# A graph layer on one Trainium2 core: the f32 products moved into one run, edge one-hots compared in f16 and widened by ScalarE, one gathered block fewer

## The chip, the cores and the metric

The kernel runs on one core of one Trainium2 chip. The metric is the device time of one execution in microseconds (us); lower is better. Engines are named as in the profile: PE is TensorE (PEld its weight loads), DVE is VectorE, ACT is ScalarE, POOL is GpSimd, and SP is SyncE, which here only issues transfers.

## What is computed

A layer of a graph network on 6250 nodes of 96 values, with 206250 edges that are sorted by destination:

```python
h = maximum(layernorm(x, axis=-1), 0)
m = h[src] + edge_attr
aggr = segment_sum(m, dst, num_segments=6250)
hidden = relu(aggr @ W1 + b1)            # 96 -> 192
out = x + (1.0 + eps[0]) * h + hidden @ W2 + b2
```

Everything is f32 at the kernel's border; src and dst are int32.

## The kernel before

**Tiles.** The nodes are 49 tiles of 128. A block is one such tile of destinations. There are two kinds. The 44 main blocks (`NM`) sum h[src] by matrix products with an adjacency built on the chip. The last 5 blocks (`GATHERED`) get h[src] by indirect transfers that POOL issues (40 for each block, L473) and that add rows of h from memory to the edge rows in place. Each gathered block rides on a main block of `ATTACHED`, whose loop step does its edge product too.

**A main block** has 64 tiles of keys. DVE makes two f16 one-hots for 16 tiles at a time (`chunk`, four a block: `z` and then `lo_hot`, both at L540). PE multiplies them in groups of eight, called octets (`octet`, L925), into one of two halves of `oct_ps`. ACT copies each octet from PSUM into the adjacency tile `adj` as f16 (`read_octet`, L806). When all eight octets of a block are read, PE multiplies `adj` with the 49 tiles of `hl` (h in two f16 parts), the slots (`sum_slots`, L937). These are spread over the eight steps of the next block by `SLOTS_AFTER = (10, 2, 0, 6, 10, 8, 0, 13)`, and before the first ten PE waits until octet 7 of the block before is read.

**Edges.** The edge rows (4 groups of 128x10 rows, 480 KB each) are summed by an f32 product with an f32 one-hot `hot`, 128x1280, that DVE compares (`edge_hots`: `relative` at L662, `compare` at L668). PE does it after octet 2 (`sum_edges`, L931, 80 matmuls). There are three `hot` buffers: two for main blocks by parity and one for gathered blocks.

**The dense part** of block b runs in the loop step of b+2. ACT copies the sums to `agg` (L812), PE turns them (`turn_both`, L942 and L943) after octet 1, ACT copies the result (L818), PE makes the hidden values (`hidden`, L950) after octet 3, ACT applies Relu (L822), PE projects (`project`, L955) after octet 6, and DVE adds the residual (`finish`, L691) at the end of its step. All three products use one PSUM bank, `mlp_ps`; so the turn of a block also waits until DVE has read the projection of the block before. The keys of every second block are turned (`turn_keys`, L919 and L920) and copied by ACT (L794).

**Order.** Each engine runs its own instruction list in the order written, and waits on semaphores. Inside `for b` and `for o` the order of PE and ACT is that of the text. Octet o waits until octet o-2 is read by ACT. DVE's chunk c of block b waits for octet 2c+1 of block b-1.

**The preparation.** Keys are packed and written to memory, a histogram gives block borders, ACT makes h in 49 activations (L834) after two square roots (L829), the second behind the 24 activations of the first part and the f16 copy (L837). POOL subtracts neighbours of dst (L454), and adds b2 to all of x in two operations (L459). DVE takes the minimum of the differences (L654), makes the low parts of `hl` (L570), and the residual (L649), all ahead of its block 1. SP loads block 0, the first gathered block, then blocks 1 and 2.

Of the kernel before, what the change touches and what calls it, by code (L numbers as in the profile page):

```python
# [5 lines left out]
F32 = mybir.dt.float32  # L6
# [32 lines left out]
KEYS_AFTER = 16  # L39


def build(nc, x, src, dst, edge, w1, b1, w2, b2, eps, out):
# [15 lines left out]
    assert ZW % 2 == 0 and NT <= SPREAD and len(ATTACHED) == GATHERED and not any(a % 2 for a in ATTACHED) and ATTACHED[-1] <= NM  # L58
# [11 lines left out]
    OUT_AT = 3 * P  # L70

    with ExitStack() as ctx:
# [27 lines left out]
        hot = [sb(f"hot{k}", [P, GROUPS * GT, GROUP]) for k in range(3)]  # L100
        rel = [sb(f"rel{k}", [P, GROUPS, GT]) for k in range(3)]
# [10 lines left out]
        steps = scratch[1][0:DP + 1, 0:DW]  # L112
        S_lo = scratch[1][:, DW:2 * DW]
        early = hot[2][:, :, :].rearrange("p t w -> p (t w)")
# [52 lines left out]
        w2_sb = sb("w2_sb", [C, H, C])  # L167
        b1_sb = sb("b1_sb", [C, H])
        b2_sb = sb("b2_sb", [P, C])
# [3 lines left out]
        hid = sb("hid", [C, H, P])  # L173
# [3 lines left out]
        gather_hid = sb("gather_hid", [C, H, P])  # L177
# [49 lines left out]
        bias_added = sem("bias_added")  # L227
# [11 lines left out]
        hot_ready = sem("hot_ready")  # L239
        edges_done = sem("edges_done")  # L240
# [59 lines left out]

        def edge_rows(b):
            return gathered[1] if b == 1 else edges[b % TURN]
# [4 lines left out]
        def _(sp):  # L307
# [16 lines left out]
            sp.dma_start(w2_sb[:, :, :], w2.rearrange("(j k) c -> k j c", k=C)).then_inc(w_in, 16)  # L324
            sp.dma_start(b2_sb[:, :], b2.partition_broadcast(P)).then_inc(w_in, 16)
# [9 lines left out]
            def load_gathered(j):  # L335
                k = j % 2
# [28 lines left out]
            sp.wait_ge(res_ready, 2)  # L365
            sp.wait_ge(h_stored, 32)
            load(2)
            for b in range(TURN, NM):
                sp.wait_ge(edges_done, b - TURN + 1)
                load(b)  # L370
                if b == TURN + 1:
                    load_gathered(1)
# [53 lines left out]
        def _(pool):  # L426
# [21 lines left out]

            pool.wait_ge(row_ready, 1)
# [3 lines left out]
            pool.wait_ge(words_ready, 1)  # L453
            nc.gpsimd.tensor_tensor(steps, D[0:DP + 1, 1:DW + 1], D[0:DP + 1, 0:DW], ALU.subtract).then_inc(steps_ready, 1)  # L454
            pool.wait_ge(w_in, 16 * 5)
            nc.gpsimd.tensor_scalar(eps_sb[:, :], eps_sb[:, :], 1.0, None, ALU.add).then_inc(eps_ready, 1)
            for k in range(2):
                pool.wait_ge(h_ready, k + 1)
                nc.gpsimd.tensor_tensor(x_sb[:, ROWS[k], :], x_sb[:, ROWS[k], :],  # L459
                                        b2_sb[:, :].rearrange("p (o c) -> p o c", o=1).broadcast_to([P, ROWS[k].stop - ROWS[k].start, C]),  # L460
                                        ALU.add).then_inc(bias_added, 1)
# [3 lines left out]
            for j in range(GATHERED):  # L465
                k = j % 2
# [51 lines left out]
        def _(v):  # L518
# [6 lines left out]

            nc.vector.memset(D[96:P, :], FAR).then_inc(d_clear, 1)
            nc.vector.memset(S[96:P, :], 0).then_inc(s_clear, 1)
            nc.vector.memset(x_sb[:, NT - 1, :], 0.0).then_inc(x_clear, 1)
            v.wait_ge(iotas, 7)
            nc.vector.tensor_copy(iota_w[:, :], iota_i[:, 0:GROUP])  # L530
# [90 lines left out]
            chain(moments(HALF, NT))  # L621
            variance(1)
            pick(0)
            normal(1)

# [20 lines left out]
            def residual(k):  # L646
                v.wait_ge(eps_ready, 1)
                v.wait_ge(bias_added, k + 1)
# [3 lines left out]
            def count_falls():  # L652
                v.wait_ge(steps_ready, 1)
                chain(nc.vector.tensor_reduce(falls[:, :], steps, AX_X, ALU.min))  # L654
                nc.vector.tensor_scalar(falls[:, :], falls[:, :], 0.0, None, ALU.is_lt).then_inc(falls_ready, 1)
# [37 lines left out]
            def gathered_hots(j):  # L693
                v.wait_ge(gather_ids_in[j % 2], (j // 2 + 1) * (16 * GROUPS))
                if j >= 1:
                    v.wait_ge(gather_summed, j)
                relative(gather_dst[j % 2], slice((NM + j) * GROUPS, (NM + j + 1) * GROUPS), 2, gather_rel, j + 1)
                compare(2).then_inc(gather_hot, 1)

            def finish_gathered(j):  # L700
# [3 lines left out]
                nc.vector.tensor_tensor(gather_ob[:, :], x_sb[:, NM + j, :], key_ps[:, OUT_AT:OUT_AT + C], ALU.add).then_inc(gather_out_ready, 1)  # L704

            for b in range(NM):
                if b == 1:
                    count_falls()
                    low_part(0)
                    residual(0)  # L710
                    low_part(1)
                    residual(1)
                v.wait_ge(key_read, b // 2 + 1)
                edge_hots(b)
                if attached(b) is not None:
                    gathered_hots(attached(b))
                chunk(b, 0)
                if attached(b - 2) is not None:
                    finish_gathered(attached(b - 2))
# [4 lines left out]
                for c in range(1, CHUNKS):  # L724
# [363 lines left out]
```

## Time and profile before

| | us |
|---|---|
| median of 3 runs | 577.51 (574.16 to 578.41) |
| the profiled execution, its own time | 574.16 |
| its span, first to last instruction | 572.2 |

The mean granted clock of TensorE over the span is 0.983. The span is what the rows below divide up; the profiled execution's time is 1.96 us more than its span. Times in a timeline count from the span's start.

### The profile page before, as it was taken

How to read it: one execution, taken by the hardware profiler on the slowest of the kernel's cores; microseconds unless marked ns; L12 is line 12 of the kernel's file. 1: busy time of each engine (PE TensorE's matmuls, PEld its weight loads, DVE VectorE, ACT ScalarE, POOL GpSimd, SP SyncE). 2: the span in 40 equal slices, each digit the busy share in tenths (PEclk: the TensorE clock that was granted, in tenths of full speed). 3: DMA queues.
4: the chain of work that ended last, by engine and by line, in shares of the span. 5: the costliest groups of instructions: out<-in, count | busy, mean ns of one | idle time of the engine just before them, and what ended most of it. 6: DMA issues, size and time to landing. Idle time of an engine off the chain costs nothing.

```text
span 572.2 us, 23079 instructions
## 1 busy us (share of the span) xinstructions
PE 495.8 (87%) x9577; PEld 473.0 (83%) x9577; DVE 501.2 (88%) x641; ACT 383.3 (67%) x626; POOL 421.6 (74%) x241
## 2 busy tenths in 40 slices
PE   0303387999999999999999999999999999999995
PEld 0203286999998999998999998899999989999995
DVE  7959979799998899999799999889999997999950
ACT  1378355578776776776677777567767766777771
POOL 1254188888888888888888888888888888888500
PEclk9999789899999999999999999999999999999999
DMA  7784799988887699998699979879988887798200
GB/s 204 246 268 118 201 279 297 301 217 199 234 224 198 173 284 268 253 224 225 175 258 262 283 193 250 215 202 275 264 227 216 217 224 181 190 236 230 26 10 14
DMA packets 105537, 122.46 MB, mean 214 GB/s; under 512 B 77622, under 2 KB 79254, under 8 KB 105300
## 3 DMA queue, kind: packets, MB, share of 16 engines
q1 hardware_dynamic: 75572, 108.20, 61.4%
q0 software_dynamic: 29856, 12.73, 18.5%
q8 instruction: 78, 1.28, 0.9%
q14 instruction: 31, 0.25, 0.1%
HBM read 114.41 MB, written 6.48 MB: 211 GB/s over the span
## 4 chain that ended last, share of the span: by engine, by line
PE 63%; DVE 23%; issue 5%; ACT 3%; SPq 3%; DMA 2%; DVEq 0%; ACTq 0%
PE agg_ps L937 21%; PE oct_ps L925 16%; PE agg_ps L931 13%; DVE lo_hot L540 10%; DVE z L540 7%; PE mlp_ps L950 3%; PE mlp_ps L942 3%; PE mlp_ps L955 2%; DMA h_rows<-edges 2%; PE mlp_ps L943 2%; ACT adj L806 1%; DVE hot L547 1%; SPq L333 1%; SPq L331 1%; DVE hot L668 1%
## 5 line engine op out<-in xcount | busy, mean ns | idle before, releaser
L473 POOL DMA_INDIRECT gathered_edges<-h_rows,gather_src x200 | 376.7, 1884 | 73.5 <-issue 60.7
L806 ACT ACTIVATE adj<-oct_ps 128x784 f16<-128x784 f32 x352 | 304.8, 869 | 138.4 <-PE oct_ps L925 132.3
L937 PE MATMUL agg_ps<-hl,adj 128*128 128x192 f16 x2156 | 222.1, 246 | 0.8 <-issue 0.8
L925 PE MATMUL oct_ps<-z,lo_hot 128*128 128x98 f16 x2816 | 187.6, 209 | 31.6 <-DVE lo_hot L540 22.4
L540 DVE TENSOR_TENSOR lo_hot<-iota_z,key 128x2048 f16<-128x2048 f16 x176 | 214.2, 1217 | 0.0
L540 DVE TENSOR_TENSOR z<-z_marks,key 128x1568 f16<-128x1568 f16 x176 | 171.8, 976 | 27.2 <-PE oct_ps L925 24.2
L925 PEld LDWEIGHTS oct_ps<-z,lo_hot 128*128 128x128 f16 x2816 | 159.0, 99 | 40.0 <-issue 22.3
L937 PEld LDWEIGHTS agg_ps<-hl,adj 128*128 128x128 f16 x2156 | 178.0, 98 | 2.6 <-issue 1.3
L931 PE MATMUL agg_ps<-edges,hot 128*32 128x96 f32 x3440 | 83.4, 253 | 0.3 <-issue 0.3
L931 PEld LDWEIGHTS agg_ps<-edges,hot 128*32 128x32 f32 x3440 | 73.8, 113 | 5.0 <-issue 0.8
L668 DVE TENSOR_TENSOR hot<-iota_w,rel 128x1280 f32<-128x1280 f32 x49 | 73.1, 1493 | 1.7
L441 POOL DMA_INDIRECT win<-packed_keys,row_i x22 | 28.4, 1292 | 27.6 <-DMA packed_keys<-adj 21.2
L955 PE MATMUL mlp_ps<-w_sb,hid 96*128 96x96 f32 x176 | 28.5, 284 | 0.3 <-ACT hid L822 0.3
L822 ACT ACTIVATE hid<-mlp_ps,b_sb 96x128 f32<-96x128 f32 x88 | 26.6, 354 | 3.1 <-PE mlp_ps L950 3.1
L950 PE MATMUL mlp_ps<-aggT,w_sb 96*96 96x128 f32 x176 | 28.2, 283 | 0.4 <-ACT aggT L818 0.4
L942 PE MATMUL mlp_ps<-ident,agg 128*96 128x128 f32 x88 | 19.1, 300 | 10.0 <-DVE ob L691 9.6
L812 ACT ACTIVATE agg<-agg_ps 128x192 f32<-128x192 f32 x44 | 14.6, 331 | 14.6 <-PE agg_ps L937 14.6
L955 PEld LDWEIGHTS mlp_ps<-w_sb,hid 96*128 96x128 f32 x176 | 23.1, 191 | 0.5 <-ACT hid L822 0.5
L942 PEld LDWEIGHTS mlp_ps<-ident,agg 128*96 128x96 f32 x88 | 10.9, 164 | 14.3 <-issue 10.7
L459 POOL TENSOR_TENSOR x_sb<-x_sb,b_sb 128x2304 f32<-128x2304 f32 (+1 forms) x2 | 10.9, 5468 | 14.6 <-ACT edges L834 14.6
L950 PEld LDWEIGHTS mlp_ps<-aggT,w_sb 96*96 96x96 f32 x176 | 20.6, 164 | 0.7 <-ACT aggT L818 0.6
L834 ACT ACTIVATE edges<-x_sb,shift,rstd 128x96 f32<-128x96 f32 x49 | 17.9, 454 | 4.4 <-DVE shift L564 4.4
(122 smaller groups left out, 222.2 us busy)
## 6 DMA issues: line engine op xcount, KB each, us to landing
edges<-in_edge_attr SPq DMA_DIRECT2D x172, 480.0 KB
gathered_edges<-in_edge_attr SPq DMA_DIRECT2D x24, 480.0 KB
gathered_edges<-h_rows,gather_src POOLq DMA_INDIRECT x200
dst<-in_dst SPq DMA_DIRECT2D x176, 5.0 KB
out<-ob SPq DMA_DIRECT2D x44, 48.0 KB
packed_keys<-adj SPq DMA_DIRECT2D x1, 1632.0 KB, 6.3
h_rows<-edges SPq DMA_DIRECT2D x1, 1200.0 KB, 9.2
h_rows<-edges SPq DMA_DIRECT2D x1, 1152.0 KB, 8.4
```

Of the source, the lines that this page charges most:

```text
L441: nc.gpsimd.indirect_dma_start(out=to[:, :, :].rearrange("p e two -> p (e two)"), out_offset=None, in_=keys_dram, in_offset=bass.IndirectO ...
L473: nc.gpsimd.indirect_dma_start(out=gathered[k][:, g, t, :], out_offset=None, in_=h_dram, in_offset=bass.IndirectOffsetOnAxis(ap=gather_src ...
L540: return nc.vector.tensor_tensor(out.rearrange("p t (w two) -> p t w two", two=2), marks[0:out.shape[0], 0:width].rearrange("p (o w two) - ...
L668: return nc.vector.tensor_tensor(hot[buf][:, :, :], iota_w[:, :].rearrange("p (o w) -> p o w", o=1).broadcast_to([P, GROUPS * GT, GROUP]), ...
L806: return nc.scalar.activation(adj[k][:, :, 2 * OCT * o:2 * OCT * (o + 1)].rearrange("p h (t q) -> p t h q", q=2), oct_ps[:, o % 2, :].rear ...
L822: last = nc.scalar.activation(to[:, j, :], bank[0:C, P * (1 + j):P * (2 + j)], ACT.Relu, bias=b1_sb[:, j:j + 1])
L925: last = nc.tensor.matmul(oct_ps[:, o % 2, P * t:P * t + ZW], lo_hot[o // 2][:, at, :], z[o // 2][:, at, :], start=True, stop=True)
L931: last = nc.tensor.matmul(sums[GROUP * g:GROUP * (g + 1), :], hots[:, g * GT + t, :], rows[:, g, t, :], start=fresh and t == 0, stop=False ...
L937: last = nc.tensor.matmul(agg_ps[buf][:, 0:2 * C], adj[buf][:, h, :], hl[:, h, :], start=False, stop=(h == NT - 1), skip_group_check=True)
L942: nc.tensor.matmul(mlp_ps[0:C, 0:P], agg[:, 0:C], ident[:, :], start=True, stop=False)
L950: last = nc.tensor.matmul(bank[0:C, P * (1 + j):P * (2 + j)], w1_sb[:, j, :], turned_sums[:, :], start=True, stop=True)
L955: last = nc.tensor.matmul(bank[:, OUT_AT:OUT_AT + C], hidden_values[:, j, :], w2_sb[:, j, :], start=(j == 0), stop=(j == H - 1))
```

## The change

1. **One run of f32 products.** After octet 2 PE does, in this order: the turn of keys, the turn of a gathered block's sums, the turn of block b-2, the edge product, the gathered edge product, the hidden products (gathered, then b-2), the projections (gathered, then b-3). Before, they stood after octets 1, 2, 3, 5, 6 and 7. Turn and hidden values now use `key_ps`, the projection `mlp_ps`; the turn no longer waits for DVE's addition. b2 enters as a 97th row of W2 with a row of ones in `hid`. `finish` is one step later (b-4), after chunk 1.
2. **Edge one-hots.** DVE compares in f16 (`hot16`, `rel16`); ACT copies the f16 tile to the f32 tile `hot[0]`, 128x1280, after it has read octet 6 and before it reads octet 7. Main blocks have one f32 buffer where they had two.
3. **Four gathered blocks** in place of five, attached to blocks 14, 24, 34, 42, so there are 45 main blocks and none is attached behind the loop; windows of keys are fetched after every 7th indirect transfer in place of every 9th. The loop ends with NM, and the rest is an explicit tail.
4. **Preparation.** The subtraction on POOL comes first; ACT sums the falls with one Relu that accumulates, where DVE took a minimum. The second square root stands after 18 of the 24 activations. DVE scales the second part of h with 25 operations, and ACT applies one Relu to it. POOL's additions of b2 go. DVE does the low part of each half and the two residuals at separate places (before and inside block 1, after block 1, after block 2). SP loads block 1 ahead of the first rows of h, block 2 behind them; the first gathered load comes in the step of block 4.

```diff
+RELU_AFTER = 4
+HOTS_AFTER = 6
-GATHERED = 5
-ATTACHED = (10, 18, 26, 36, 44)
-FETCH_EVERY = 9
+GATHERED = 4
+ATTACHED = (14, 24, 34, 42)
+TAIL_CUTS = (8, 18, 34)
+FETCH_EVERY = 7
...
@@ SP
             load(0)
-            sp.wait_ge(steps_ready, 1)
-            load_gathered(0)
+            load(1)
             sp.wait_ge(h_ready, 1)
...
-            sp.wait_ge(falls_ready, 1)
-            load(1)
+            sp.wait_ge(steps_ready, 1)
+            load(2)
...
                 sp.wait_ge(edges_done, b - TURN + 1)
+                if b == TURN + 1:
+                    load_gathered(0)
+                    sp.wait_ge(res_ready, 2)
+                    sp.wait_ge(h_stored, 32)
                 load(b)
...
@@ DVE
+            pick(0)
             variance(1)
-            pick(0)
             normal(1)
+            v.wait_ge(norm_ready, 2)
+            for t in range(HALF, NT):
+                last = nc.vector.tensor_scalar(h_sb[:, t, :], x_sb[:, t, :], rstd[:, t:t + 1], shift[:, t:t + 1], ALU.mult, ALU.add)
+            last.then_inc(scaled_ready, 1)
...
             def edge_hots(b):
                 v.wait_ge(ids_in[b % TURN], (b // TURN + 1) * (16 * GROUPS))
-                if b >= 2:
-                    v.wait_ge(edges_done, b - 1)
-                relative(dst_sb[b % TURN], slice(b * GROUPS, (b + 1) * GROUPS), b % 2, rel_ready, b + 1)
-                compare(b % 2).then_inc(hot_ready, 1)
+                if b >= 1:
+                    v.wait_ge(hot_ready, b)
+                nc.vector.tensor_tensor(rel16[:, :, :, :],
...
+                one_hots(hot16[:, :, :], rel16[:, :, :, :].rearrange("p g t two -> p (g t) two"), iota_z, GROUPS * GT, GROUP).then_inc(narrow_ready, 1)
...
@@ ACT
+            def next_hots(b):
+                act.wait_ge(narrow_ready, b + 1)
+                if b >= 1:
+                    act.wait_ge(edges_done, b)
+                nc.scalar.activation(hot[0][:, :, :], hot16[:, :, :], ACT.Copy).then_inc(hot_ready, 1)
...
+                    if o == HOTS_AFTER and b + 1 < NM:
+                        next_hots(b + 1)
...
@@ PE
+                    octet(o).then_inc(oct_done, 1)
+                    if o == EDGES_AFTER:
...
+                        if b >= 2:
+                            next_turn(b - 2)
                         pe.wait_ge(hot_ready, b + 1)
                         pe.wait_ge(edges_in[b % TURN], (b // TURN + 1) * (16 * GROUPS))
+                        sum_edges(edge_rows(b), hot[0], agg_ps[b % 2][:, 0:C], True).then_inc(edges_done, 1)
...
                         if b >= 2:
+                            next_hidden(b - 2)
...
+                        if b >= 3:
+                            next_project(b - 3)
+                    if b >= 1 and SLOTS_AFTER[o]:
                         if o == SLOTS_FIRST:
                             pe.wait_ge(oct_read, b * OCTS)
...
+            pe.wait_ge(oct_read, NM * OCTS)
+            sum_slots((NM - 1) % 2, 0, TAIL_CUTS[0])
+            next_turn(NM - 2)
+            sum_slots((NM - 1) % 2, TAIL_CUTS[0], TAIL_CUTS[1])
+            next_hidden(NM - 2)
+            next_project(NM - 3)
+            sum_slots((NM - 1) % 2, TAIL_CUTS[1], TAIL_CUTS[2])
+            next_project(NM - 2)
+            sum_slots((NM - 1) % 2, TAIL_CUTS[2], NT).then_inc(agg_done, 1)
+            next_turn(NM - 1)
+            next_hidden(NM - 1)
+            next_project(NM - 1)
```

## Rows read from the trace of the kernel before

**Rows 1.** The page: busy time of each engine, and PE's granted clock in 40 slices

```profile
PE 495.8 (87%) x9577; PEld 473.0 (83%) x9577; DVE 501.2 (88%) x641; ACT 383.3 (67%) x626; POOL 421.6 (74%) x241
...
PEclk9999789899999999999999999999999999999999
```

**Rows 2.** Timeline of PE in one block: start, length, work, count [idle before]

```profile
302.56 0.99 PE L937 MATMUL agg_ps<-hl,adj 128*128 128x192 f16 x10
303.38 0.53 PE L925 MATMUL oct_ps<-z,lo_hot 128*128 128x98 f16 x8
303.90 0.43 PE L942 MATMUL mlp_ps<-ident,agg 128*96 128x128 f32 x2
...
310.35 0.52 PE L925 MATMUL oct_ps<-z,lo_hot 128*128 128x98 f16 x8
310.71 0.65 PE L955 MATMUL mlp_ps<-w_sb,hid 96*128 96x96 f32 x4
311.19 0.53 PE L925 MATMUL oct_ps<-z,lo_hot 128*128 128x98 f16 x8
...
312.99 0.99 PE L937 MATMUL agg_ps<-hl,adj 128*128 128x192 f16 x10
...
323.67 0.99 PE L937 MATMUL agg_ps<-hl,adj 128*128 128x192 f16 x10
```

**Rows 3.** Timeline of ACT in the same block

```profile
303.94 0.87 ACT L806 ACTIVATE adj<-oct_ps 128x784 f16<-128x784 f32 x1 [0.33 <-issue]
...
307.37 0.87 ACT L806 ACTIVATE adj<-oct_ps 128x784 f16<-128x784 f32 x1 [1.21 <-PE oct_ps L925]
...
309.45 0.61 ACT L822 ACTIVATE hid<-mlp_ps,b_sb 96x128 f32<-96x128 f32 x2
309.95 2.67 ACT L806 ACTIVATE adj<-oct_ps 128x784 f16<-128x784 f32 x3
```

**Rows 4.** Timeline of ACT: four octet reads with nothing to wait for

```profile
59.87 3.14 ACT L806 ACTIVATE adj<-oct_ps 128x784 f16<-128x784 f32 x4
```

**Rows 5.** Groups of ACT instructions by shape: xcount | busy us, mean ns | idle before

```profile
L837 ACT ACTIVATE hl<-edges 128x2400 f16<-128x2400 f32 x1 | 2.2, 2202 | 0.0
L837 ACT ACTIVATE hl<-edges 128x2304 f16<-128x2304 f32 x1 | 2.1, 2123 | 0.0
```

**Rows 6.** Groups of DVE instructions by shape

```profile
L540 DVE TENSOR_TENSOR lo_hot<-iota_z,key 128x2048 f16<-128x2048 f16 x176 | 214.2, 1217 | 0.0
L540 DVE TENSOR_TENSOR z<-z_marks,key 128x1568 f16<-128x1568 f16 x176 | 171.8, 976 | 27.2 <-PE oct_ps L925 24.2 <-issue 2.5
L668 DVE TENSOR_TENSOR hot<-iota_w,rel 128x1280 f32<-128x1280 f32 x49 | 73.1, 1493 | 1.7
...
L570 DVE SCALAR_TENSOR_TENSOR hl<-edges,hl 128x2304 f16<-128x2304 f32 x1 | 5.7, 5692 | 0.0
...
L570 DVE SCALAR_TENSOR_TENSOR hl<-edges,hl 128x2400 f16<-128x2400 f32 x1 | 2.6, 2646 | 0.0
L649 DVE SCALAR_TENSOR_TENSOR x_sb<-edges,eps_sb,x_sb 128x2304 f32<-128x2304 f32 x1 | 2.6, 2605 | 0.0
```

**Rows 7.** Timeline of the preparation and the first blocks: ACT, DVE, PE

```profile
25.88 5.84 ACT L834 ACTIVATE edges<-x_sb,shift,rstd 128x96 f32<-128x96 f32 x16 [1.51 <-DVE shift L564]
...
25.76 4.08 DVE L547 BATCH_NORM_STATS2 hot<-x_sb 128x6 f32<-128x96 f32 x25
...
38.45 0.32 DVE L563 RECIPROCAL rstd<-rstd 128x25 f32<-128x25 f32 x1 [6.60 <-ACT rstd L829]
...
45.12 1.47 PE L925 MATMUL oct_ps<-z,lo_hot 128*128 128x98 f16 x16 [12.46 <-DVE lo_hot L540]
...
99.73 0.71 PE L942 MATMUL mlp_ps<-ident,agg 128*96 128x128 f32 x2 [3.97 <-DVE ob L691]
...
111.62 0.99 PE L937 MATMUL agg_ps<-hl,adj 128*128 128x192 f16 x10
```

**Rows 8.** Timeline of PE around attached block 10

```profile
178.43 0.43 PE L942 MATMUL mlp_ps<-ident,agg 128*96 128x128 f32 x2 [1.28 <-DVE ob L691]
...
181.45 1.89 PE L931 MATMUL agg_ps<-gathered_edges,hot 128*32 128x96 f32 x80
```

**Rows 9.** Timeline of PE: the last slots of the kernel

```profile
562.58 1.24 PE L937 MATMUL agg_ps<-hl,adj 128*128 128x192 f16 x13
```

More of the change, by code:

```diff
@@ L57, in build @@
     assert SLOT_CUTS[OCTS] == NT
-    assert ZW % 2 == 0 and NT <= SPREAD and len(ATTACHED) == GATHERED and not any(a % 2 for a in ATTACHED) and ATTACHED[-1] <= NM
+    assert ZW % 2 == 0 and NT <= SPREAD and len(ATTACHED) == GATHERED and not any(a % 2 for a in ATTACHED) and ATTACHED[-1] <= NM - 3
     DP = 126
@@ L299, in attached, with gathered_buffer @@
             return ATTACHED.index(b) if b in ATTACHED else None
+        def gathered_buffer(j):
+            return (j + 1) % 2
         def edge_rows(b):
-            return gathered[1] if b == 1 else edges[b % TURN]
+            return gathered[b % 2] if b in (1, 2) else edges[b % TURN]
         block = ctx.enter_context(nc.Block())
@@ L716, in _ @@
                     gathered_hots(attached(b))
+                if b == 0:
+                    v.wait_ge(falls_ready, 1)
                 chunk(b, 0)
[L718 to L719 removed]
                 if b == 1:
@@ L826, in _, with deviation, high_part @@
             nc.scalar.activation(packed[:, :, 1].bitcast(F32), S_lo, ACT.Copy).then_inc(lows_ready, 1)
-            for k in range(2):
+            act.wait_ge(falls_clear, 1)
+            act.wait_ge(steps_ready, 1)
+            nc.scalar.activation(steps.bitcast(F32), steps, ACT.Relu, scale=-1.0, accum_out=falls[:, 0:1]).then_inc(falls_ready, 1)
+            def deviation(k):
                 act.wait_ge(var_ready, k + 1)
                 nc.scalar.activation(rstd[:, ROWS[k]], stat[:, 2, ROWS[k]], ACT.Sqrt).then_inc(std_ready, 1)
-                act.wait_ge(norm_ready, k + 1)
-                for t in range(ROWS[k].start, ROWS[k].stop):
-                    if t == KEYS_AFTER:
-                        next_keys(0)
-                    last = nc.scalar.activation(h_sb[:, t, :], x_sb[:, t, :], ACT.Relu, bias=shift[:, t:t + 1], scale=rstd[:, t:t + 1])
-                last.then_inc(h_ready, 1)
+            def high_part(k):
@@ L836, in _ @@
                 act.wait_ge(h_ready, k + 1)
                 nc.scalar.activation(hl[:, ROWS[k], 0:C], h_sb[:, ROWS[k], :], ACT.Copy, scale=SCALE).then_inc(high_ready, 1)
-            act.wait_ge(w_in, 16 * 5)
-            for b in range(NM + 2):
+            deviation(0)
+            act.wait_ge(norm_ready, 1)
+            for t in range(HALF):
+                if t == KEYS_AFTER:
+                    next_keys(0)
+                if t == SQRT_AFTER:
+                    deviation(1)
+                last = nc.scalar.activation(h_sb[:, t, :], x_sb[:, t, :], ACT.Relu, bias=shift[:, t:t + 1], scale=rstd[:, t:t + 1])
@@ new lines, in _ @@
+                    if o == EDGES_AFTER:
+                        if b >= 2:
+                            act.wait_ge(aggT_done, b - 1)
+                        if b % 2 == 0 and b // 2 + 1 < MPAIRS:
+                            next_keys(b // 2 + 1)
+                        if behind is not None:
+                            act.wait_ge(gather_aggT_done, behind + 1)
+                            take_turned(gather_aggT, 0).then_inc(gather_aggT_ready, 1)
+                        if b >= 2:
+                            next_turned(b - 2)
@@ L869, in _ @@
+            for n in range(NM - 2, NM):
+                next_sums(n)
+                next_turned(n)
+                next_relu(n)
             act.wait_ge(need_ready, 1)
@@ L966, in _, with next_turn, next_hidden, output_free @@
             pe.wait_ge(w_in, 16 * 5)
-            for b in range(NM + 2):
+            def next_turn(n):
+                pe.wait_ge(sums_ready, n + 1)
+                if n >= 1:
+                    pe.wait_ge(hid_ready, n)
+                turn_both().then_inc(aggT_done, 1)
+            def next_hidden(n):
+                pe.wait_ge(aggT_ready, n + 1)
+                hidden(aggT, TURN_AT).then_inc(hid_done, 1)
+            def output_free(n):
+                if n >= 1:
+                    pe.wait_ge(out_ready, n)
+                else:
+                    pe.wait_ge(keep_ready, 1)
@@ new lines, in _ @@
+                        if here is not None:
+                            k = gathered_buffer(here)
+                            pe.wait_ge(gather_hot, here + 1)
+                            pe.wait_ge(gather_done[k], (here // 2 + 1) * (16 * GROUPS * GT))
+                            if here >= 1:
+                                pe.wait_ge(gather_agg_read, here)
+                            sum_edges(gathered[k], hot[1], agg_ps[b % 2][:, 2 * C:3 * C], False).then_inc(gather_summed, 1)
+                        if b % 2 == 0 and b // 2 + 1 < MPAIRS:
+                            pe.wait_ge(key_read, b // 2 + 2)
@@ new lines, in _ @@
+                        if behind is not None:
+                            pe.wait_ge(aggT_ready, b - 1)
+                            pe.wait_ge(gather_aggT_ready, behind + 1)
+                            hidden(gather_aggT, 0).then_inc(gather_hid_done, 1)
+                        if b >= 2:
+                            next_hidden(b - 2)
+                        if attached(b - 2) is not None:
+                            output_free(b - 3)
+                            project(gather_hid, GATHERED_OUT_AT).then_inc(gather_out_done, 1)
```

265 lines of the change are left out of this document (125 added, 140 removed).

## The prediction

> **What bounds the kernel now.** I read the page first. PE and DVE are both busy 87 to 88% of the span, ACT 67% [rows 1]; an average does not say which of them ends a block, so I went to the timelines. A block runs from the start of its first ten slots to the next such start: 302.56 to 312.99, 10.43 us, and with a key turn 312.99 to 323.67, 10.68 us [rows 2]; mean 10.56. PE has almost no hole in it. The one that shows is the turn at 303.90: the octet ahead of it starts at 303.38 and an octet takes 0.36 us where the next thing is free to start (310.35 to 310.71), so 0.16 us is wait. In some blocks it is larger, 1.28 us ahead of attached block 10, for DVE's addition [rows 8]. PE bounds the steady part, with DVE close behind.
>
> The third view is ACT in the same block [rows 3]. The reader should see where its slack lies. It is idle 1.21 us during the edge product, and from octet 4 on it has none: the Relu pair at 309.45 is followed at 309.95 by three reads that end at 312.62, and PE needs the last of them at 312.99. The slack in front of the slots is 0.37 us. ACT's 33% of idle time is elsewhere.
>
> The fourth view is the start [rows 7]: PE's first octet is at 45.12, since the reciprocal at 38.45 waited 6.60 us for the second square root; the slots of block 3 (done in step 4) start at 111.62.
>
> **The change in a steady block.** I take the parts in PE's order, and call S the start of the first ten slots.
>
> From S to octet 6: 310.35 - 302.56 = 7.79 us before. The turn's wait goes (-0.16: other bank, and the Relu it now waits for is a step old). The projection moves in from behind octet 6: 311.19 - 310.71 = 0.48, of which I take 0.04 as the price of a change to f32 that one run saves (bounds 0 and 0.16, the difference between four f32 matmuls there and one octet's 0.36, rounded up; it moves a block by at most 0.12). Turn, edges and hidden values keep their length. That gives 7.79 - 0.16 + 0.44 = 8.07 us.
>
> From octet 6 to the next S by PE alone: 312.99 - 310.35 = 2.64, less the projection 0.48, is 2.16. Octet 7 would then start at 310.71, but needs read 5, which ended at 309.95 + 0.87 = 310.82: +0.11, so 2.27. The block would take 10.34. The one run alone is thus worth only 0.09 us a block: the projection had covered a read.
>
> From octet 6 to the next S by ACT: a read starts 0.56 us after its octet (303.38 to 303.94 [rows 2, 3]). Reads without waits follow each other in (3.14 - 0.87)/3 = 0.76 us [rows 4]. Then comes the new copy, and only then read 7, which takes 0.87. So 0.56 + 0.76 + copy + 0.87 = 2.19 + copy.
>
> The copy: no ACT row has 1280 elements from SBUF in f16. The nearest are the copies to `hl`: 2202 and 2123 ns for 2400 and 2304 elements, so 0.823 ns an element, and 2123 - 1024 x 0.823 = 1280 ns for 1280 [rows 5]; a follower starts 0.11 us before the end (0.87 against 0.76), so 1.17 us. Bounds: below, half of it, 0.6, if two-byte input went at twice the rate; above 1.5, DVE's row for the same output (1493 ns [rows 6]). I take 1.17, as the rows are of the same engine and operation. The Trainium skill, "ScalarE: Activation LUTs", section "What ACT_TABLE_LOAD costs", says that ScalarE takes the same time per element for fp32 and bf16; by it the copy is at 1.17 and the lower bound falls away. No row here has a 16-bit source.
>
> So octet 6 to S is 2.19 + 1.17 = 3.36 us, 1.09 more than PE needs. The block takes 8.07 + 3.36 = 11.43 us, with keys 0.25 more, 11.68; mean 11.56 against 10.56. **The wait moves to the first ten slots, for ACT, about 1.1 us in each block.** Behind PE's waiting instruction stand all slots, octet 1 and the rest; nothing else can go ahead.
>
> DVE's compare: two f16 rows give 1217 and 976 ns for 2048 and 1568 elements, 0.50 ns an element, so 0.83 for 1280 against 1.49 [rows 6]. The 0.66 us saved is off the path: DVE only gets more idle time. If ACT did not bind, PE at 10.34 would still lie above DVE's load, so the gain is nothing either way.
>
> **Attached blocks.** A second edge product is 1.8 us [rows 8]; a turn, hidden values and projection some 1.0; the Relu pair of the gathered block delays read 6 by 0.3. I take 3.1 us each, bounds 2.8 and 4.5. Four make 12.4. POOL, whose work no engine waits for before block 14, starts to gather about when it did (the load it needs is issued once block 1's edges are summed, near 60 us), has the longer blocks, and stays ahead: nothing.
>
> **The start.** The activations of ACT follow in 5.84/16 = 0.365 us [rows 7]; the square root after 18 is at 32.5, so DVE's shift is done at 33.3. Then 25 scalings, not in the trace; nearest is the statistics row of the same size, 4.08/25 = 0.163 us each [rows 7]: 37.4 (bounds 0.1 and 0.25 each, 36 to 39.6). Rel and compare 1.0, the first chunk 2.0: octet 0 at 40.4, 4.7 us earlier. From 38.4 DVE has, up to chunk 0 of block 3: three blocks of chunks (3 x 8.1), picks 0.4, two low parts and two residuals at 2.6 (10.4; the 5.69 us of the first low part stood beside POOL's addition, which goes [rows 6]), three compares at 1.0, a wait of 1.3 for the count of falls (it stands behind PE's block 0, which ACT's reads and its first copies pace; an estimate from the reads' 0.76, bounds 0 and 4), and the chunk, 2.0: 41.4, so 79.8. DVE bounds this part. The Trainium skill, "SBUF — State Buffer", section "Who interferes with whom", says that a DVE instruction with two SBUF inputs contends with a GpSimd one that reads SBUF; without it I would keep 5.69, and the end would be 3 us later.
> In PE's block 2, octet 0 waits for DVE until 79.8 less what DVE does after that chunk (chunk 0, compare, residual, three chunks and a pick: 2.0 + 1.0 + 2.6 + 6.3), 67.9, and part of the block runs at a low clock, as after the idle 3.97 us at 99.73 (the eighth slice of the clock shows 8 [rows 1, 7]); I allow 2.5 us. S of step 3: 68.3 + 8.07 - 0.44 (no projection yet) + 0.25 + 2.5 + 3.36 = 82.0; S of step 4: 93.5, against 111.62. **The start gains 18 us** (bounds 10 and 22).
>
> **What costs nothing.** ACT's Relu over the differences is done before its first square root, in time in which it waited; POOL's subtraction likewise ends before the keys are stored, and its fetches, now behind it, wait for that transfer anyway. If either were late, octet 0 would be late by the same. The loads: SP issues blocks 1 and 2 earlier than before, 2 MB each; block 3 needs only block 0's edges summed, and block 4 the second residual, some 15 us before PE wants it at 95. The move of the addition to a later step frees PE from DVE; a wait there would show as a hole at the projection.
>
> **The sum.** From step 4 to step 44: 20 x 11.43 + 20 x 11.68 = 462.2, attached 12.4: S of step 44 at 568.1. Octet 6 at +8.07, its last read +2.19 (no copy follows): 578.4. 49 slots at 0.082 us ((303.38 - 302.56)/10) are 4.0, f32 work among them 1.9, the last matmul's end 0.2: 584.5. From the end of the slots to the end of the span took 572.2 - 563.82 = 8.4 [rows 9]: 592.9. The profiled execution's own time is 1.96 above its span: 594.9. It lay 3.35 us under the median of the runs (574.16 to 577.51), so by the same share the median is 598.
>
> **Rivals.**
> *The copy is hidden* (the other side). For it: ACT has 33% idle [rows 1], and DVE, close to PE, gets 0.66 us a block back. If PE does not wait for ACT, blocks take 10.34 and 10.59, 1.09 less in each of 41: 598 - 45 = 553. It decides once what stands between reads 6 and 7 costs under 0.1 us. Against it: the 1.21 us of idle is at the edge product, and the slack before the slots is 0.37 [rows 3].
> *The copy at half price*, 0.6: 0.57 less in 41 blocks, 575. For it, only the lack of a 16-bit row.
> *The start gives half*: a load or the ids of block 4, issued only after the second residual (79.8 - 2.0 - 1.0 = 76.8), arrive late, or the 25 scalings are slow. 598 + 9 = 607. For it: these loads are 2 MB behind each other.
> *The clock falls* at each wait of 1.1 us. After the 3.97 us idle it did, after 1.28 us at 178 its slice stayed at 9 [rows 1, 8]. If a quarter of each block's 10.34 us of work ran at half speed: 41 x 2.6 = 107 more, about 705.
>
> **How the numbers follow.** Forecast 0.68 (own range 588 to 609), hidden 0.13, half price 0.06, half start 0.09, clock 0.04. The range 574 to 612 takes in all but the hidden copy and the clock. About 1% is what a measurement of this kernel tells from no change (572 to 583 is the same): faster 0.14, same 0.08, slower 0.78.
>
> **What would show it.** Right: in the timeline the ACT copy (128x1280) near 1.28 us between reads 6 and 7; PE's slots x10 with some 1.0 us of idle put down to ACT `adj`; blocks of 11.4 and 11.7 us; DVE busy share down; octet 0 near 40 us. Wrong: blocks near 10.4 (copy hidden or cheap), S of step 4 past 100 us, or granted clock below 0.95 after 120 us.

## The result and the profile after

| | before | after |
|---|---|---|
| median, us (range) | 577.09 (574.14 to 583.69) | 597.09 (594.79 to 597.81) |
| profiled span, us | 572.2 | 594.0 |
| mean granted clock | 0.983 | 0.990 |

The time is 1.0339 of that before, 95% interval 1.0308 to 1.0371: 3.4% slower. The prediction said 598 us.

The page of the kernel after, parts 1, 2 and 4, which answers to [rows 1]:

```profile
PE 504.9 (85%) x9695; PEld 474.2 (80%) x9695; DVE 477.9 (80%) x676; ACT 415.8 (70%) x658; POOL 334.5 (56%) x200
...
PEclk9998899999999999999999999999999999999998
...
PE 59%; ACT 18%; DVE 9%; issue 8%; DMA 2%; SPq 2%; ACTq 0%; DVEq 0%
```

No engine is busier than 85%. Busy shares alone would not say what bounds this kernel. The chain that ended last says more: 18% of it is ACT, nearly half of that the new copy (`ACT hot L886` 8%). So ACT is on the path although it is busy only 70% of the span. The timeline of PE over two blocks (start, duration, engine, line, operation, tiles, count, and in brackets the idle time ahead and who ended it) shows where; compare [rows 2]:

```profile
304.75 0.53 PE L978 MATMUL oct_ps<-z,lo_hot 128*128 128x98 f16 x8
306.15 1.00 PE L990 MATMUL agg_ps<-hl,adj 128*128 128x192 f16 x10 [0.87 <-ACT adj L818]
...
310.96 0.58 PE L1008 MATMUL mlp_ps<-w_sb,hid 97*128 97x96 f32 x4
...
314.44 1.06 PE L978 MATMUL oct_ps<-z,lo_hot 128*128 128x98 f16 x16
315.34 1.23 PE L990 MATMUL agg_ps<-hl,adj 128*128 128x192 f16 x13
316.41 0.53 PE L978 MATMUL oct_ps<-z,lo_hot 128*128 128x98 f16 x8
317.80 1.00 PE L990 MATMUL agg_ps<-hl,adj 128*128 128x192 f16 x10 [0.86 <-ACT adj L818]
...
329.24 1.00 PE L990 MATMUL agg_ps<-hl,adj 128*128 128x192 f16 x10 [0.86 <-ACT adj L818]
```

Octets 6 and 7 stand together at 314.44. The octet at 316.41 is octet 0 of the next block, which goes ahead of the slots. An octet takes 0.36 us where the next thing is free, and yet the slots start 1.39 us after it. They wait for read 7, that of the block just ended. The timeline of ACT in the same stretch says what kept it; compare [rows 3]:

```profile
313.56 0.60 ACT L834 ACTIVATE hid<-key_ps,b_sb 96x128 f32<-96x128 f32 x2
314.05 1.82 ACT L818 ACTIVATE adj<-oct_ps 128x784 f16<-128x784 f32 x2
315.75 1.26 ACT L886 ACTIVATE hot<-hot 128x1280 f32<-128x1280 f16 x1
316.90 0.84 ACT L818 ACTIVATE adj<-oct_ps 128x784 f16<-128x784 f32 x1
```

ACT has no pause from the Relu on. The copy stands between read 6 and read 7, and read 7 starts at 316.90. Octet 7 has long been done by then: the 13 slots behind it start at 315.34. From slots to slots a block takes 317.80 - 306.15 = 11.65 us with a key turn and 329.24 - 317.80 = 11.44 without, against 10.68 and 10.43 [rows 2]. The view of waits (what waits, for whom: total us, times, longest) has the same for the whole run:

```profile
PE agg_ps L990 <- ACT adj L818: 34.9, 43, 0.9
```

Two rows of the page's costliest groups, of DVE's compare and ACT's copy (busy us, mean ns of one, then idle ahead), show what the change bought and what it paid:

```profile
L886 ACT ACTIVATE hot<-hot 128x1280 f32<-128x1280 f16 x45 | 56.7, 1259 | 1.5 <-DVE hot L551 1.5
L551 DVE TENSOR_TENSOR hot<-iota_z,rel 128x1280 f16<-128x1280 f16 x45 | 37.1, 825 | 1.6
```

DVE's compare fell from 1493 ns [rows 6] to 825, DVE's busy time from 88% to 80%. No block became shorter by it.

### The profile page after: what moved, and what is told of

The parts are those of the page before. It is cut to its first block, busy times and chain, and to the rows that moved or that the text cites. A ratio compares the mean times of both kernels' runs of the same rounds, so it can differ in the third digit from the quotient of the medians.

```text
span 594.0 us, 23529 instructions
## 1 busy us (share of the span) xinstructions
PE 504.9 (85%) x9695; PEld 474.2 (80%) x9695; DVE 477.9 (80%) x676; ACT 415.8 (70%) x658; POOL 334.5 (56%) x200
## 4 chain that ended last, share of the span: by engine, by line
PE 59%; ACT 18%; DVE 9%; issue 8%; DMA 2%; SPq 2%; ACTq 0%; DVEq 0%
PE agg_ps L990 20%; PE oct_ps L978 14%; PE agg_ps L984 13%; ACT adj L818 8%; ACT hot L886 8%; PE key_ps L1003 5%; PE mlp_ps L1008 3%; DVE lo_hot L551 2%; PE key_ps L995 2%; DVE z L551 2%; PE key_ps L996 2%; DMA gathered_edges<-in_src 1%; ACT edges L858 1%; DVE edges L638 1%; ACT hid L834 1%
## 5 line engine op out<-in xcount | busy, mean ns | idle before, releaser
L481 POOL DMA_INDIRECT gathered_edges<-h_rows,gather_src x160 | 293.6, 1835 | 96.1 <-issue 48.5
L886 ACT ACTIVATE hot<-hot 128x1280 f32<-128x1280 f16 x45 | 56.7, 1259 | 1.5 <-DVE hot L551 1.5
L551 DVE TENSOR_TENSOR hot<-iota_z,rel 128x1280 f16<-128x1280 f16 x45 | 37.1, 825 | 1.6
L1003 PE MATMUL key_ps<-aggT,w_sb 96*96 96x128 f32 x180 | 30.1, 290 | 0.7 <-ACT aggT L830 0.4
L834 ACT ACTIVATE hid<-key_ps,b_sb 96x128 f32<-96x128 f32 x90 | 27.2, 355 | 2.2 <-PE mlp_ps L1008 1.5
L1008 PE MATMUL mlp_ps<-w_sb,hid 97*128 97x96 f32 (+1 forms) x180 | 26.7, 270 | 0.7 <-ACT hid L834 0.7
L1003 PEld LDWEIGHTS key_ps<-aggT,w_sb 96*96 96x96 f32 x180 | 20.9, 162 | 6.6 <-ACT aggT L830 0.6
L1008 PEld LDWEIGHTS mlp_ps<-w_sb,hid 97*128 97x128 f32 (+1 forms) x180 | 23.7, 192 | 0.9 <-ACT hid L834 0.9
L705 DVE TENSOR_TENSOR ob<-x_sb,mlp_ps 128x96 f32<-128x96 f32 x45 | 11.2, 248 | 16.4 <-PE mlp_ps L1008 16.4
L995 PE MATMUL key_ps<-ident,agg 128*96 128x128 f32 x90 | 18.2, 285 | 0.4 <-ACT agg L824 0.4
L996 PE MATMUL key_ps<-ident,agg 128*96 128x128 f32 x90 | 17.2, 273 | 0.0
```

Source lines behind the costliest of these rows:

```text
L481: nc.gpsimd.indirect_dma_start(out=gathered[k][:, g, t, :], out_offset=None, in_=h_dram, in_offset=bass.IndirectOffsetOnAxis(ap=gather_src ...
L551: return nc.vector.tensor_tensor(out.rearrange("p t (w two) -> p t w two", two=2), marks[0:out.shape[0], 0:width].rearrange("p (o w two) - ...
L834: last = nc.scalar.activation(to[0:C, j, :], key_ps[0:C, at + P * j:at + P * (j + 1)], ACT.Relu, bias=b1_sb[:, j:j + 1])
L886: nc.scalar.activation(hot[0][:, :, :], hot16[:, :, :], ACT.Copy).then_inc(hot_ready, 1)
L995: nc.tensor.matmul(key_ps[0:C, TURN_AT:TURN_AT + P], agg[:, 0:C], ident[:, :], start=True, stop=False)
L1003: last = nc.tensor.matmul(key_ps[0:C, at + P * j:at + P * (j + 1)], w1_sb[:, j, :], turned_sums[:, :], start=True, stop=True)
```

## The experiments

The theory: ACT's copy lies on the path between read 6 and read 7 and costs each block about 1.05 us, and the rest of the change is a gain, most of it at the start. The rivals: the longer blocks come from the new order of PE's f32 products; or from the clock, which falls at each wait; or the copy would be hidden in another place. Ratios are to the kernel before, timed beside each kernel on the same chip, with their 95% intervals.

### One part undone: DVE makes the one-hots in f32 again

```diff
@@ the kernel after, DVE edge_hots
-                nc.vector.tensor_tensor(rel16[:, :, :, :], ..., ALU.subtract).then_inc(rel_ready, 1)
-                one_hots(hot16[:, :, :], ..., iota_z, GROUPS * GT, GROUP).then_inc(narrow_ready, 1)
+                relative(dst_sb[b % TURN], slice(b * GROUPS, (b + 1) * GROUPS), b % 2, rel_ready, b + 1)
+                compare(b % 2).then_inc(hot_ready, 1)
@@ ACT
-                    if o == HOTS_AFTER and b + 1 < NM:
-                        next_hots(b + 1)
```

> The changed kernel with its part 2 undone: VectorE compares the edge one-hots in f32 again (three f32 buffers), ScalarE copies nothing. If the copy between reads 6 and 7 is the cause: blocks of 10.34 us (10.59 with keys), PE's slots x10 with no idle for ACT, 1.09 us less in each of 41 blocks, so 597 - 45 = 552 us, ratio to before 0.957. If instead the one run of f32 products costs by itself (rival): blocks stay above 11 us and the time near 590. If VectorE's longer compare (1.49 against 0.82 us) binds in its place: blocks of 10.6 or more and 560 or more.

Measured: 560.8 us, ratio 0.971 (0.9658 to 0.9763). PE's timeline has no wait at the slots (304.12 is octet 0, as 316.41 above):

```profile
304.12 0.53 PE L962 MATMUL oct_ps<-z,lo_hot 128*128 128x98 f16 x8
304.49 0.99 PE L974 MATMUL agg_ps<-hl,adj 128*128 128x192 f16 x10
...
314.88 0.99 PE L974 MATMUL agg_ps<-hl,adj 128*128 128x192 f16 x10
```

The block takes 10.39 us, 1.05 less than after, with PE's new order kept. So the order is not what makes blocks longer, and the part with the f16 one-hots costs 597.1 - 560.8 = 36 us. Without it the change is 2.9% faster than before. This run takes out three things together: the copy, the f16 compare and the single f32 buffer. The compare became shorter by the change. The single buffer held nobody up in the kernel after: ahead of the copy ACT waited 1.5 us in the whole run, and that for DVE (row L886 above). What is left is the copy, and the runs below that move it and double it bear this out.

Where did it miss its 552? 41 blocks at 1.05 would be 43 us, and 36 came. The traces put about 4 us of the difference up to step 8, where blocks took 11.1 to 13.57 us in place of 10.39 and 10.59. Another 2 us lie in the attached blocks (3.2 to 3.7 us extra, against 2.9 to 3.2 after) and 2 in three blocks between steps 19 and 23; these I did not trace. The longest of the waits at the start, in PE's timeline and then in DVE's:

```profile
119.32 0.54 PE L962 MATMUL oct_ps<-z,lo_hot 128*128 128x98 f16 x8 [3.05 <-DVE lo_hot L548]
```

```profile
115.52 0.20 DVE L669 TENSOR_TENSOR rel<-dst,gbase 128x40 f32<-128x40 int32 x1 [4.62 <-issue]
```

What DVE needs there is the ids of block 6, whose load stands on SP behind the load of the second gathered block; that this order is the reason is tested further down. DVE's chunks, and PE behind them, came later. The kernel after wants these loads later, and its blocks there show no such wait.

The gain that is left lies at the start. The slots of step 4 start at 95.02, where they stood at 111.62 before: 16.6 us. From there to the end of the span it is 465.6 us against 460.6 before, with one main block more. No run undoes part 4 alone, so which of its pieces brought how much is not shown.

### Part 2 alone, in the kernel before

```diff
@@ the kernel before, DVE edge_hots: as in the kernel after; one f32 buffer for main blocks
@@ ACT
+                    if o == 6 and b + 1 < NM:
+                        next_hots(b + 1)
```

> The kernel before with part 2 alone: f16 compare, ScalarE's copy after the read of octet 6, one f32 buffer. S to octet 6 is 7.63 us (the turn's wait goes, as VectorE is faster), octet 6 to S 0.56 + 0.76 + 1.17 + 0.87 = 3.36, the block 10.99 us against 10.43: 0.56 x 41 = 23 more, less about 3 for larger waits for VectorE that go: 597 us, ratio 1.035. If part 2 only hurts together with the one run: within 1% of 577.

Measured: 591.07 us, ratio 1.0249 (1.0196 to 1.0303). PE's slots:

```profile
142.56 1.00 PE L953 MATMUL agg_ps<-hl,adj 128*128 128x192 f16 x10 [0.54 <-ACT adj L813]
...
153.56 1.00 PE L953 MATMUL agg_ps<-hl,adj 128*128 128x192 f16 x10 [0.55 <-ACT adj L813]
...
164.79 1.00 PE L953 MATMUL agg_ps<-hl,adj 128*128 128x192 f16 x10 [0.55 <-ACT adj L813]
```

Blocks of 11.00 and 11.23: the 10.99 that the walk gave. From octet 6 to the slots it takes 3.34 us (142.56 - 139.22), as in the kernel after (3.36), since ACT's list there is the same. The block is 0.44 shorter because the projection stands inside this stretch, where ACT binds and it costs nothing, and not ahead of it. The total is 6 us lower than expected. The expectation had already taken off 3 us for waits for DVE that go, and these are seen: PE waits 1.02 us for DVE's addition in place of the 3.97 of [rows 7], and the slots of step 4 start 3.1 us earlier (108.50). Another 3 us or so went in the blocks behind, which in the kernel before are uneven. The rest I did not trace.

### The copy at another place

```diff
@@ the kernel after
-HOTS_AFTER = 6
+HOTS_AFTER = 7
```

> The changed kernel with the copy one place later, after octet 7 is read (HOTS_AFTER 7). By the theory PE no longer waits ahead of the slots, but the copy now stands in front of read 0 of the next block, which octet 2 needs: S to octet 2 takes 2.06 in place of 1.35 us, the block 8.07 + 2.27 + 0.71 = 11.05 us against 11.43, so 0.38 x 41 = 16 us less, 581 us. The wait should be at octet 2 for ACT. A rival under which the copy's place does not matter (only its load on ScalarE) gives 597.

Measured: 584.51 us, ratio 1.0146 (1.0089 to 1.0203). PE's timeline:

```profile
301.30 0.99 PE L990 MATMUL agg_ps<-hl,adj 128*128 128x192 f16 x10
...
303.37 0.52 PE L978 MATMUL oct_ps<-z,lo_hot 128*128 128x98 f16 x8 [0.55 <-ACT adj L818]
...
312.62 0.99 PE L990 MATMUL agg_ps<-hl,adj 128*128 128x192 f16 x10
```

The wait at the slots is gone and one of 0.55 stands ahead of octet 2, which needs read 0, now behind the copy. This block, with keys, takes 11.32; one without takes 11.1, where 11.05 was expected.

```diff
@@ the kernel after
-HOTS_AFTER = 6
+HOTS_AFTER = 3
```

> The changed kernel with the copy after the read of octet 3 (HOTS_AFTER 3), so that the wait is not in one place. Followed through: read 3 at S + 5.56, copy 6.32, read 4 7.49, Relu 8.25, reads 5, 6, 7 at 8.75, 9.51, 10.27, the last ends at 11.14; PE's octets 6, 7 and 0 then wait for reads 4, 5 and 6, and the next S is near 11.4. So blocks of 11.4 as in the changed kernel and 597 us, while the idle of PE stands at octets 6 and 7 in place of the slots. If only the slots' wait counted (rival), the copy would be hidden here: 553 to 565.

Measured: 599.27 us, ratio 1.0376 (1.0293 to 1.0459); blocks of 11.40 and 11.61. PE's timeline:

```profile
306.23 0.52 PE L978 MATMUL oct_ps<-z,lo_hot 128*128 128x98 f16 x8 [0.23 <-ACT adj L818]
...
307.36 0.53 PE L978 MATMUL oct_ps<-z,lo_hot 128*128 128x98 f16 x8 [0.61 <-ACT adj L818]
```

The wait is now split over octets 6 and 7; a third, expected at octet 0, does not show. Of the three places tried, two cost the same (1.0 us a block over the first experiment's 10.39), and one costs two thirds of that (0.7). None hides the copy, because from octet 3 to octet 0 ACT has as much to do as PE. Only the run of f32 products leaves it idle (2.15 us ahead of 311.94 in the kernel after), and there the copy can't go: it writes the one f32 buffer that the edge product is reading. With two f32 buffers it could stand in that gap, which is longer than the copy. That was not run, so it is not shown that a copy on ACT must cost time in this kernel; shown is that it does with one buffer, at three places.

### The copy twice

```diff
@@ the kernel after, ACT next_hots
+                nc.scalar.activation(again[:, :, :], hot16[:, :, :], ACT.Copy)
                 nc.scalar.activation(hot[0][:, :, :], hot16[:, :, :], ACT.Copy).then_inc(hot_ready, 1)
```

> The changed kernel with the copy made twice (the first into a spare f16 tile that nobody reads), so all outputs are computed. By the theory each block is longer by the copy's 1.17 us in full: blocks of 12.6 us, 44 x 1.17 = 51 more, 648 us. If something else holds the block (the order of f32 products, PE's own work), less than 25 more.

Measured: 673.71 us, ratio 1.1681 (1.162 to 1.1741). 45 copies at 1.16 are 52 us; 77 came. In PE's timeline some blocks are as expected, others not:

```profile
167.58 1.00 PE L992 MATMUL agg_ps<-hl,adj 128*128 128x192 f16 x10 [2.02 <-ACT adj L819]
168.42 0.53 PE L980 MATMUL oct_ps<-z,lo_hot 128*128 128x98 f16 x8
...
180.18 1.11 PE L992 MATMUL agg_ps<-hl,adj 128*128 128x192 f16 x10 [2.02 <-ACT adj L819]
181.08 0.86 PE L980 MATMUL oct_ps<-z,lo_hot 128*128 128x98 f16 x8
...
194.51 1.75 PE L992 MATMUL agg_ps<-hl,adj 128*128 128x192 f16 x10 [2.01 <-ACT adj L819]
```

The first block takes 180.18 - 167.58 = 12.60 us, the figure expected. The second has keys and would take 12.8; it takes 14.33, and the octet after its first slots lasts 0.86 us and not 0.53: PE runs at the lower of its two levels there. The table of windows (time, busy us and count of PE, PEld, DVE, ACT and POOL, granted clock, DMA share, GB/s) has the clock, first of the kernel after, then of this one:

```profile
300.00:400.00 100.00, 92.80 (x1813) 87.95 (x1811) 81.94 (x101) 74.45 (x119) 59.32 (x33) 1.00 0.80 214
```

```profile
300.00:400.00 100.00, 84.07 (x1543) 79.28 (x1540) 71.49 (x87) 72.51 (x108) 48.53 (x29) 0.93 0.65 172
```

So the rival of the clock is real, but not at this kernel's waits: 0.86 us in each block leave the clock at 1.00, and 2.0 us in each block don't. From step 3 on, 19 of this run's blocks have such a stretch, and each is some 1.5 to 1.6 us longer than 12.6 or, with keys, 12.8: about 30 us, enough for the 25 that the copies leave unexplained.

### What is left at the start

The next kernels stand on the first experiment. They load the second gathered block four steps later, to free the ids of block 6.

```diff
@@ the first experiment's kernel, SP
-                if b == TURN + 2:
+                if b == TURN + 6:
                     load_gathered(1)
```

> The kernel with VectorE's f32 one-hots (blocks of 10.4 us) and the second gathered load issued four steps later (block 9 in place of 5), behind the ids of block 6. In that kernel PE waited 3.05 us at 119.3 for a one-hot, and VectorE 4.6 us for ids that stood behind this load. If the order of loads is the cause: block 5 takes 10.6 in place of 13.57, about 3 us less, 558. If the DMA queues are simply full at that time: no change, 561.

> The late-load kernel once more, unchanged, as the measure for the two others on the same chip: 558 us, ratio 0.968.

Measured: 558.51 us, ratio 0.9678 (0.9618 to 0.9739), and again, 559.82, ratio 0.9677 (0.9615 to 0.974). The wait of block 5 went (10.40 us in both), so the order of the loads was its cause; but in the second profile a block before it took 13.2 us in place of 11.1. The gain of 1 to 2 us over 560.8 can't be told from none; the waits for loads at the start change place from one execution to the next.

```diff
@@ the kernel of the experiment above: no DVE scalings
+            for t in range(HALF, NT):
+                last = nc.scalar.activation(h_sb[:, t, :], x_sb[:, t, :], ACT.Relu, bias=shift[:, t:t + 1], scale=rstd[:, t:t + 1])
```

> The late-load kernel with the second part of h made by 25 activations on ScalarE again, without VectorE's 25 scalings (6.08 us in the changed kernel's trace, 0.243 each, where the prediction took 0.163). Octet 0 of block 0 comes 6 us earlier (37 in place of 43), but ScalarE's first read of an octet comes 5 us later (50 in place of 45), and PE's third octet waits for it. If ScalarE's chain decides (theory): 0 to 4 us slower than the late-load kernel, about 561. If VectorE's list decides: 6 us faster, 552.

Measured: 561.08 us, ratio 0.9683 (0.9626 to 0.9741), against 559.82 for the kernel that it is built on: no difference can be told. PE's timeline says why:

```profile
38.94 1.47 PE L959 MATMUL oct_ps<-z,lo_hot 128*128 128x98 f16 x16 [7.25 <-DVE lo_hot L547]
...
50.10 0.81 PE L959 MATMUL oct_ps<-z,lo_hot 128*128 128x98 f16 x8 [9.69 <-ACT adj L806]
```

In the kernel that it is built on the first octet stands at 43.49 and the third (octet 2) at 45.61. Here the first came 4.5 us earlier, and the third waited 9.69 us for a read and came 4.5 us later: ACT was at its 25 activations (9.05 us from 37.95). The scalings went from DVE's list to ACT's, which then ended last.

### One gathered block fewer

```diff
@@ the first experiment's kernel
-GATHERED = 4
-ATTACHED = (14, 24, 34, 42)
-FETCH_EVERY = 7
+GATHERED = 3
+ATTACHED = (18, 30, 42)
+FETCH_EVERY = 5
```

> The kernel with VectorE's f32 one-hots and three gathered blocks in place of four (attached to 18, 30, 42; windows after every 5th transfer): one main block of 10.5 us more, one attachment of 2.9 less, 7.6 us more: 568. So the price of part 3 (five to four) is measured by its repeat. If the stretches in which transfers run full cost more than that, less than 3 more.

Measured: 568.78 us, ratio 0.9846 (0.9785 to 0.9907), 8.0 more than the first experiment where 7.6 was expected. One main block more, 10.5 us, takes the place of one attached block's extra, 2.9. Part 3 of the change went one such step, from five to four; what going back would bring was not run.

### The projection, to cover read 5

In the kernel after, the projection stands in the f32 run, and octet 7 waits for read 5. The walk gave the run 0.09 us a block and no more for this reason. Two ways to move it back:

```diff
@@ the first experiment's kernel, PE
-                        if b >= 3:
-                            next_project(b - 3)
+                    if o == 6 and b >= 3:
+                        next_project(b - 3)
@@ DVE: finish(b - 4) after chunk 2, in place of after chunk 1
```

> The kernel with VectorE's f32 one-hots and the projection put back behind octet 6 (finish after chunk 2). By the prediction's step the projection there covers read 5, for which octet 7 waits 0.11 us, and costs 0.04 for one more change to f32: blocks 0.07 shorter, about 3 us less in all, 558. If the one run is worth more than that (rival), it is slower, 565.

Measured: 627.08 us, ratio 1.0843 (1.0768 to 1.0918), far from both theories. The view of waits and ACT's timeline show a wait of my own making:

```profile
ACT hid L827 <- PE mlp_ps L992: 80.9, 43, 1.9
```

```profile
304.75 0.62 ACT L827 ACTIVATE hid<-key_ps,b_sb 96x128 f32<-96x128 f32 x2 [1.90 <-PE mlp_ps L992]
```

The Relu of b-2, after octet 4, writes `hid`, of which there is one, and the projection of b-3 that reads the old values now comes after octet 6. ACT stood 1.9 us in front of three reads, and octet 7 waited 1.48 us for one of them, in blocks of 11.96 and 12.16 us. The mended form projects b-2, whose Relu is two octets old:

```diff
@@ the kernel with the later load, PE
+                    if o == 6 and b >= 2:
+                        next_project(b - 2)
@@ DVE: finish(b - 3) after chunk 2, in place of finish(b - 4)
```

> The late-load kernel with the projection of block b-2 behind octet 6, as in the kernel before, so that the Relu ahead of it has no wait (in the earlier trial the projection of b-3 stood there, and ScalarE's Relu after octet 4 waited 1.9 us in each block for the one buffer of hidden values: 627 us). By the prediction's step blocks are 10.32 us in place of 10.39 (read 5 is covered, 0.11; one more entry into f32, 0.04), 3 us less than the late-load kernel, about 555. Rival: VectorE, which has some 0.3 us of slack a block, loses it at the addition; then 558 or more.

Measured: 553.93 us, ratio 0.9578 (0.9515 to 0.9641). PE's timeline:

```profile
307.31 0.52 PE L961 MATMUL oct_ps<-z,lo_hot 128*128 128x98 f16 x8
307.67 0.65 PE L991 MATMUL mlp_ps<-w_sb,hid 97*128 97x96 f32 x4
308.16 0.53 PE L961 MATMUL oct_ps<-z,lo_hot 128*128 128x98 f16 x8
...
309.95 0.99 PE L973 MATMUL agg_ps<-hl,adj 128*128 128x192 f16 x10
```

Octet 7 follows the projection without a wait, and the block takes 10.29 us (10.50 with keys), 0.10 less than the first experiment's. This kernel is 4.2% faster than the one before and beats both. Its runs (551.72 to 556.63) lie under all those of its own base in the same comparison (558.41 to 562.26); 41 blocks at 0.1 account for 4 of the 5.9 us.

## Why the prediction was right

**The wait in the steady block: right, and for the reason given.** Each term, as forecast and as measured:

| term | forecast | after |
|---|---|---|
| from the slots to octet 6, with keys | 8.07 + 0.25 | 8.29 (314.44 - 306.15) |
| the copy; its follower starts after | 1.28; 1.17 | 1.259; 1.15 |
| octet 6 to the slots | 3.36 | 3.36 (317.80 - 314.44) |
| block without and with keys | 11.43, 11.68 | 11.44, 11.65 |
| extra of an attached block | 3.1 | 2.87, 2.88, 3.24 (the fourth: 2.42 up to step 44) |
| step 4 to step 44 | 474.6 | 475.1 (568.55 - 93.46) |

The method that worked was to walk one block with both engines' lists at once, and to ask at each hand-over which side comes last. The average said that ACT was idle for a third of the time; the walk said that none of that idle time lies ahead of the slots. The first experiment confirms the other branch too: with the copy gone the block is at 10.39, where the walk had 10.34.

**The price of the copy** came from two rows of the same engine with different sizes [rows 5]. The half-price rival fell: from an f16 source the copy took 1259 ns, where the rows with f32 sources gave an estimate of 1280. By the Trainium skill, "ScalarE: Activation LUTs", section "What ACT_TABLE_LOAD costs", an activation with immediate operands takes 186 ns and 0.833 ns an element, which makes an estimate of 1252 ns here. The trace agrees, with 1259.

**The f16 compare** (0.83 forecast, 825 ns) was right, and worth nothing: in the first experiment, with the compare back in f32, the blocks are at PE's 10.39 and 10.59, so DVE does not bind there either.

**The start: right in its end, not in its parts.** The mis-sized term is the 25 scalings. Their row in DVE's timeline after the change:

```profile
33.67 6.08 DVE L638 TENSOR_SCALAR edges<-x_sb,rstd,shift 128x96 f32<-128x96 f32 x25
```

They took 0.243 us each, not 0.163: the size was taken from an operation of the same shape but another kind. It lay inside the stated bounds (0.1 to 0.25). Octet 0 came at 42.93, not 40.4. Yet the slots of step 3 and step 4 were forecast at 82.0 and 93.5 and stand at:

```profile
82.03 1.00 PE L990 MATMUL agg_ps<-hl,adj 128*128 128x192 f16 x10 [0.72 <-ACT adj L818]
...
93.46 1.00 PE L990 MATMUL agg_ps<-hl,adj 128*128 128x192 f16 x10 [0.50 <-ACT adj L818]
```

The agreement to 0.1 us is luck. The 2.5 us of delay were given back by allowances that were too large. The wait for the count of falls, put at 1.3, does not show, so the slots of step 2 start at 69.23, only 0.9 later than the forecast 68.3. The block behind them takes 12.80 us, 1.6 more than its terms without the allowance for a low clock, which was 2.5; that gave back the 0.9. The start did gain 18 us over the 111.62 of before. The first low part, 5.69 us beside POOL's addition [rows 6], took 2.55 now that the addition is gone. Before, it started at 53.11, and the addition ran until 56.39 in POOL's timeline:

```profile
50.50 5.89 POOL L459 TENSOR_TENSOR x_sb<-x_sb,b_sb 128x2400 f32<-128x2400 f32 x1 [9.22 <-ACT edges L834]
```

Waiting 3.28 us for that end and then taking 2.55 makes 5.83. The Trainium skill, "SBUF — State Buffer", section "Who interferes with whom", says that a DVE instruction with two SBUF inputs contends with a GpSimd instruction that reads SBUF. The trace agrees in size, though no run here put the addition back alone.

**Not foreseen**: small waits in block 4, in DVE's timeline:

```profile
89.25 0.24 DVE L687 TENSOR_TENSOR rel<-dst,gbase 128x80 f16<-128x80 int32 x1 [2.46 <-issue]
...
94.57 0.59 DVE L629 TENSOR_SCALAR keyT<-win,base 128x128 f32<-128x128 int32 x1 [2.20 <-DMA win<-packed_keys,row_i]
```

They made that block 13.77 us long (107.23 - 93.46) in place of 11.65. The rival "the start gives half" named the ids of block 4 as what could be late; they were, by 2.5 us and not by 9. The attached blocks, 11.4 us in all up to step 44 where 12.4 were forecast, and the blocks with keys, each 0.03 cheaper, gave most of it back, which is luck again.

**The end** came as forecast: slots over at 585.2 (584.5), span 594.0 (592.9).

**The rivals.** The hidden copy is refuted for one f32 buffer by every run in which the copy stands, at three places. The clock did not fall after 120 us; the run with two copies shows that its condition was not far off, as a wait of 2.0 us a block was enough for part of it (about 25 us, where the rival had 107).

## What to carry to other kernels

Work moved to an engine with idle time costs nearly its full length (here 1.05 us of 1.15) if it lands in a stretch where the receiving engine's hand-over is the later one; so look for the idle time at that place in the list, not in the share. Walk one block of both lists for each place that the order allows before choosing one: here three places gave blocks of 11.4, 11.1 and 11.4 us, and not moving the work at all gave 10.4. When a product is moved out from between two hand-overs, ask which read it was covering, and how many buffers its input has.

## What the runs showed of the hardware

- **The granted clock and waits.** With a wait of 0.86 us in every block the clock stayed at 1.00. With one of 2.0 us in every block it fell in 19 of them: f16 matmuls ran at the lower of the two levels (1.2 GHz in place of 2.4) just after the wait, and the block took 14.1 to 14.4 us and not 12.6 or 12.8. Equal waits, 2.02 us at 167.58 and at 180.18, had different outcomes, so the wait alone does not decide; what else does stays open. In between lies the run with the projection of b-3 behind octet 6: with a wait of 1.48 us in its blocks the clock was hardly touched, as its table of windows shows:

```profile
300.00:400.00 100.00, 87.47 (x1685) 83.72 (x1681) 81.81 (x95) 62.22 (x103) 57.46 (x32) 0.98 0.76 204
400.00:500.00 100.00, 87.08 (x1761) 83.33 (x1753) 83.21 (x95) 63.33 (x106) 56.58 (x33) 1.00 0.71 185
```

- **An f16 source on ACT.** The copy of 1280 elements from SBUF took 1259 ns to f32 and, in the run with two copies, 1258 ns to f16; the f32 to f16 copies of 2304 and 2400 elements took 2123 and 2202 ns [rows 5].
- **Small DVE operations with two operands that point to a column** (128x96, f32): 0.243 us from one to the next, 324 ns of one. On ACT the same scaling with Relu took 9.05/25 = 0.362 us.
